# Graph attention passes: the destination terms' parts reach the look-up's operand by a small transfer per group in place of a copy on VectorE

## The chip, the cores and the metric

The kernel is one program on one core of a Trainium2 chip. The metric is device time in microseconds, as the median of several runs. Engines are named as the profile names them: PE is TensorE's matmul, PEld its weight load, DVE is VectorE, ACT is ScalarE, POOL is GpSimd, and SP is SyncE, which here only issues transfers.

## The reference, cut to what matters

The network has two graph attention layers, an attention block over the nodes, two layers that sum neighbours, and a linear layer, each with a residual. The change touches the two attention layers. There are 6250 nodes and 106250 edges sorted by destination; the first layer has two heads, the second one.

```python
el = jnp.einsum('nhd,hd->nh', z, a_l)
er = jnp.einsum('nhd,hd->nh', z, a_r)
e = el[src] + er[dst]
e = jnp.where(e > 0, e, NEG_SLOPE * e)
m = jax.ops.segment_max(e, dst, num_segments=num_nodes)
ex = jnp.exp(e - m[dst])
s = jax.ops.segment_sum(ex, dst, num_segments=num_nodes)
alpha = ex / s[dst]
msg = z[src] * alpha[:, :, None]
out = jax.ops.segment_sum(msg, dst, num_segments=num_nodes)
```

`er[dst]` and `m[dst]` must be known for each edge. The kernel holds them for each destination and looks them up with a one-hot matmul. That look-up is where the change lies.

## The kernel before, in words

Destinations are cut into 49 blocks of 128. A step is 128 edges of one block; eight steps (`GS`) are a group, and an attention pass handles 110 groups (`NG`). A pass is `edge_pass` with `attend` set: "e1" with two heads, "e2" with one. The engines run separate programs, in loops of four slots a turn, and meet only by semaphores.

In slot s, by engine:

- POOL (L903) gathers the 128 rows of each of eight steps with one indirect transfer a step, into a ring of four groups.
- ACT scales the one-hot matrices with the source terms (`mask`, L1146), and later the gathered rows with their weights (L1169).
- PE turns the masked one-hots (`flip`, L1082), looks up the destination terms of the group before (L1120), and sums the rows of the group before that (`sum_step`, L1097).
- DVE reduces the turned one-hots to a maximum for each destination and step (L976), copies the destination terms' parts for this group into `known` (L980), forms the bound on the score (`lifted`, L986), makes the next one-hots (L924), takes in the new rows' terms (L932), compares the places for the look-up (`pick_t`, L1001), runs the maximum through the steps (L1010), splits it into two bf16 parts in `known` (L1017, L1020), and adds the eight sums of the older group (`add`, L962), with the small score operations between these.
- SP loads the places of the group's edges, `dl_ring` (L914), as soon as the comparison of two groups before has freed the buffer.

The look-up multiplies a one-hot by `known`. `known` has two buffers, one a group in turn. It holds for each step 2 x heads columns, in three bf16 parts that are summed in PSUM: the destination terms (three parts) and the running maximum (two parts; the third stays zero). The three parts of all steps are made once before each pass, in `spread_attention` (L798 to L804), and lie in `er_parts`. PE starts the 24 small matmuls of a group after waiting for the maximum's parts (`max_set`), for `pick_t` (`dl_free`) and for the last reader of their result (`edge_read`); sums 3 to 7 of pass e1 follow them in PE's program, and DVE's fourth `add` waits for sum 3.

The copy that the change removes, and the operation behind it that waits for the reduction (L980 and L986):

```python
nc.vector.tensor_copy(known[:, r, :, :, 0:heads].rearrange("p i j h -> p i h j"),
                      core.er_parts[:, :, 0:heads, cols(gm, GS)])
dve.wait_ge(top_read, 2 * s)
nc.vector.scalar_tensor_tensor(
    lifted, top, core.low[:, 0:1], core.er_steps[:, 0:heads, cols(gm, GS)].rearrange("p h j -> p j h"),
    ALU.add, ALU.add).then_inc(lifted_set, 1)
```

Of the kernel before, what the change touches and what calls it, by code (L numbers as in the profile page):

```python
# [7 lines left out]
BF16 = mybir.dt.bfloat16  # L8
I32 = mybir.dt.int32
ALU = mybir.AluOpType  # L10
# [16 lines left out]
GS = 8  # L27
NG = -(-(-(-E // P) + NB) // GS)
RING = 4
# [727 lines left out]
                                    prod[:, 0:D].rearrange("p (h d) -> p h d", h=heads), AX.X, ALU.add)  # L757


def spread_attention(nc, core, heads, w2=None, vecs2=None):  # L760

    sb = core.work
    turned = sb[0:NB, 0:heads * P].rearrange("b (h p) -> b h p", h=heads)
    small = sb[:, 1024:1024 + 256]
    with ExitStack() as st:
        min_set, min_turned, min_all, min_spread, er_turned, er_copied, er_spread, w_in = sems(
            nc, st, "min_set min_turned min_all min_spread er_turned er_copied er_spread w2_in")
        block = st.enter_context(nc.Block())

        if w2 is not None:  # L770
            @block.sync
            def _(sp):
                load_attention(core, sp, w2, vecs2, core.w2_wide, w_in)

        @block.vector
        def _(dve):
            nc.vector.tensor_reduce(small[:, 0:1], core.el[:, 0:heads], AX.XY, ALU.min).then_inc(min_set, 1)
            dve.wait_ge(min_turned, 1)
            nc.vector.tensor_reduce(small[0:1, 1:2], core.bank(0, P)[0:1, :], AX.X, ALU.min).then_inc(min_all, 1)
            dve.wait_ge(min_spread, 1)  # L780
            nc.vector.tensor_scalar(core.low[:, 0:1], core.bank(1, 1), -1.0, None, ALU.add)
            nc.vector.tensor_scalar(core.low[:, 1:2], core.bank(1, 1), -1.0, 1.0, ALU.mult, ALU.add)
            dve.wait_ge(er_turned, heads)
            for h in range(heads):
                last = nc.vector.tensor_copy(turned[:, h], core.bank(2, heads * P)[0:NB, h * P:(h + 1) * P])
            last.then_inc(er_copied, 1)
            if w2 is not None:
                attention_columns(nc, core, dve, 1, core.w2_wide, w_in)
            er, parts = core.er_steps, core.er_parts
            for h in range(heads):  # L790
                dve.wait_ge(er_spread, h + 1)
                nc.vector.tensor_copy(core.er_steps[:, h].rearrange("p (a k) -> p a k", a=2),
                                      core.psum[:, 2048 + h * 1024:3072 + h * 1024]
                                      .rearrange("p (a k) -> p a k", a=2)[:, :, 0:SK // 2])

            rest = core.work[:, 2048:2048 + heads * SK].rearrange("p (h k) -> p h k", h=heads)
            dve.drain()
            nc.vector.tensor_copy(parts[:, 0, 0:heads], er[:, 0:heads])  # L798
            dve.drain()
            nc.vector.tensor_tensor(rest, er[:, 0:heads], parts[:, 0, 0:heads], ALU.subtract)  # L800
            dve.drain()
            nc.vector.tensor_copy(parts[:, 1, 0:heads], rest)
            dve.drain()
            nc.vector.tensor_tensor(parts[:, 2, 0:heads], rest, parts[:, 1, 0:heads], ALU.subtract)  # L804

        @block.tensor
        def _(pe):
            pe.wait_ge(min_set, 1)
            nc.tensor.transpose(core.bank(0, P)[0:1, :], small[:, 0:1], core.ident[:]).then_inc(min_turned, 1)
            for h in range(heads):  # L810
                nc.tensor.transpose(core.bank(2, heads * P)[0:NB, h * P:(h + 1) * P], core.er[:, h], core.ident[:])\
                    .then_inc(er_turned, 1)
            pe.wait_ge(min_all, 1)
            nc.tensor.matmul(core.bank(1, 1), core.ones[0:1, :], small[0:1, 1:2], start=True, stop=True).then_inc(min_spread, 1)
            pe.wait_ge(er_copied, 1)
            for h in range(heads):
                for a in range(2):
                    last = nc.tensor.matmul(core.bank(4 + 2 * h + a, SK // 2), turned[:, h],
                                            core.step_sel[:, a * (SK // 2):(a + 1) * (SK // 2)], start=True, stop=True)
                last.then_inc(er_spread, 1)  # L820


def edge_pass(nc, core, name, table, row, heads, attend):
# [15 lines left out]
    if attend:  # L839
        masked = take(G4 * P).rearrange("p (j h d) -> p j h d", j=GS, h=heads)  # L840
        weighted = take(2 * GS * heads * unit).rearrange("p (r j n) -> p r j n", r=2, j=GS)
        pick_t = take(GS * P).bitcast(BF16).rearrange("p (r j e) -> p r j e", r=2, j=GS)
        dl_ring = take(GS * P).bitcast(BF16).rearrange("p (r n) -> p r n", r=2)
        edge = take(10 * G4).rearrange("p (n j h) -> p n j h", n=10, j=GS)
        lift = take(RING * G4).rearrange("p (r j h) -> p r j h", r=RING, j=GS)
        run_max = take(2 * heads * (GS + 1)).rearrange("p (r h j) -> p r h j", r=2, h=heads)
        kept_max = take(heads * (2 * GS + 1)).rearrange("p (h j) -> p h j", h=heads)
        known = take(6 * G4).bitcast(BF16).rearrange("p (r i j n) -> p r i j n", r=2, i=3, j=GS)
        scale = take(RING * G4).rearrange("p (r j h) -> p r j h", r=RING, j=GS)
        top, lifted, slope, drop_a, drop, term, term_s, gap, gap_c, weight = (edge[:, n] for n in range(10))  # L850
        assert low <= AGG0
# [24 lines left out]
    with ExitStack() as st:  # L876
        names = ("idx_set pick_set terms_set masked_set turned_done top_read max_set edge_done gap_set "
                 "weight_set scale_set dl_free weighted_set lifted_set slope_set run_set part_set kept_set drop_set "
                 "fall_set term_set score_set edge_read").split()
        (idx_set, pick_set, terms_set, masked_set, turned_done, top_read, max_set, edge_done, gap_set,  # L880
         weight_set, scale_set, dl_free, weighted_set, lifted_set, slope_set, run_set, part_set, kept_set,
         drop_set, fall_set, term_set, score_set, edge_read) = sems(
            nc, st, " ".join(f"{name}_{x}" for x in names))

        rows_in = [core.stack.enter_context(nc.semaphore(f"{name}_rows_in{r}")) for r in range(RING)]
        sums_done = ring_sems(nc, st, f"{name}_sums_done", GS)
        added = ring_sems(nc, st, f"{name}_added", GS)
        dl_in = ring_sems(nc, st, f"{name}_dl_in", 2)
        block = st.enter_context(nc.Block())

        @block.gpsimd
# [16 lines left out]
        if attend:  # L908
            @block.sync
            def _(sp):  # L910
                def slot(s, c, t):

                    ge(sp, dl_free, s - 1)
                    sp.dma_start(dl_ring[:, c % 2],  # L914
                                 core.dl_rows.rearrange("k e -> (k e)")[cols(s, GS * P)].partition_broadcast(P))\
                        .then_inc(dl_in[c % 2], 16)
                unrolled(sp, NG, RING, slot, 4, 2)

        @block.vector
        def _(dve):  # L920
# [14 lines left out]
            def slot(s, c, t):  # L935
# [36 lines left out]
                if mid:  # L972

                    for a in range(2):
# [2 lines left out]
                            top.rearrange("p j h -> p (j h)")[:, a * (G4 // 2):(a + 1) * (G4 // 2)],  # L977
                            turned[:, (c - 1) % TURNED].rearrange("p (a n e) -> p a n e", a=2, e=P)[:, a], AX.X, ALU.max).then_inc(top_read, 1)

                    nc.vector.tensor_copy(known[:, r, :, :, 0:heads].rearrange("p i j h -> p i h j"),  # L980
                                          core.er_parts[:, :, 0:heads, cols(gm, GS)])
                    if r == 0:
                        nc.vector.tensor_copy(kept_max[:, :, 0:1], kept_max[:, :, 2 * GS:2 * GS + 1])

# [18 lines left out]
                if mid:  # L1003

                    reset = core.step_reset[:, cols(gm, GS)]
                    now = run_max[:, r, :, 1:GS + 1]
                    part = [known[:, r, i, :, heads:2 * heads].rearrange("p j h -> p h j") for i in range(2)]
                    dve.wait_ge(slope_set, s)
                    for h in range(heads):
                        nc.vector.tensor_tensor_scan(run_max[:, r, h, 1:GS + 1], reset, slope[:, :, h],  # L1010
                                                     run_max[:, 1 - r, h, GS:GS + 1], ALU.add, ALU.max)\
                            .then_inc(run_set, 1)
# [47 lines left out]
            if attend:  # L1060
                nc.vector.memset(run_max, 0.0)
                nc.vector.memset(kept_max, 0.0)
                nc.vector.memset(known, 0.0)
            nc.vector.tensor_copy(iota_ps, core.iota_col[:])
            dve.drain()
            select(0, 0, 0)
# [5 lines left out]
        def _(pe):  # L1072
# [13 lines left out]
            def slot(s, c, t):  # L1086
# [25 lines left out]
                if mid:  # L1112

                    pe.wait_ge(max_set, s)
                    pe.wait_ge(dl_free, s)

                    ge(pe, edge_read, s - 1)
                    for j in range(GS):
                        for i in range(3):
                            last = nc.tensor.matmul(at_edge[:, j], pick_t[:, (c + 1) % 2, j],  # L1120
                                                    known[:, (c + 1) % 2, i, j], start=(i == 0), stop=(i == 2))
                    last.then_inc(edge_done, 1)
                if old:
                    for j in range(first, GS):
# [1126 lines left out]
```

## Time and profile before

| | us |
|---|---|
| median of 3 runs | 5479.72 (5475.77 to 5483.09) |
| profiled execution, own time | 5489.49 |
| its span | 5487.6 |
| DVE busy | 3809.6 (69%) |
| PE busy | 3725.9 (68%) |
| POOL busy | 3513.6 (64%) |
| ACT busy | 2167.7 (40%) |

The shares are means over stages with different limits. The mean granted clock of TensorE over the span is 0.858. Pass e1 lies at about 186 to 1380 us of the span, pass e2 at about 1475 to 2605; the two `spread_attention` calls stand just ahead of them.

### The profile page before, as it was taken

How to read it: one execution, taken by the hardware profiler on the slowest of the kernel's cores; microseconds unless marked ns; L12 is line 12 of the kernel's file. 1: busy time of each engine (PE TensorE's matmuls, PEld its weight loads, DVE VectorE, ACT ScalarE, POOL GpSimd, SP SyncE). 2: the span in 40 equal slices, each digit the busy share in tenths (PEclk: the TensorE clock that was granted, in tenths of full speed). 3: DMA queues.
4: the chain of work that ended last, by engine and by line, in shares of the span. 5: the costliest groups of instructions: out<-in, count | busy, mean ns of one | idle time of the engine just before them, and what ended most of it. 6: DMA issues, size and time to landing. Idle time of an engine off the chain costs nothing. (4 is left out here: it accounts for less than half of the span.)

```text
span 5487.6 us, 85666 instructions
## 1 busy us (share of the span) xinstructions
PE 3725.9 (68%) x19039; PEld 2613.9 (48%) x19039; DVE 3809.6 (69%) x10932; ACT 2167.7 (40%) x7111; POOL 3513.6 (64%) x3746
## 2 busy tenths in 40 slices
PE   5566676776667776767787766666667666666658
PEld 3455555555444444444446444444445444444445
DVE  6699999999678888888776655555553555555556
ACT  0499999999265566565540000000003000000004
POOL 1477777776177777776530777777771777777762
PEclk7799999999799899999898888888777777788879
DMA  3344444444244444444205333333332333333332
GB/s 100 104 126 126 126 124 127 126 124 109 81 131 132 132 130 132 132 130 107 80 28 155 106 105 105 105 105 105 105 102 76 105 105 104 105 104 105 105 90 93
DMA packets 285828, 602.90 MB, mean 110 GB/s; under 512 B 70680, under 2 KB 143702, under 8 KB 285735
## 3 DMA queue, kind: packets, MB, share of 16 engines
q0 software_dynamic: 169600, 466.20, 31.3%
q1 hardware_dynamic: 102714, 122.83, 7.6%
q10 hardware_dynamic: 13420, 12.85, 0.7%
q8 instruction: 32, 0.52, 0.0%
q14 instruction: 62, 0.50, 0.0%
HBM read 555.40 MB, written 46.21 MB: 110 GB/s over the span
## 5 line engine op out<-in xcount | busy, mean ns | idle before, releaser
L903 POOL DMA_INDIRECT work<-rows_gat,idx_ring x1760 | 1668.0, 948 | 827.7 <-issue 508.6
L1829 POOL DMA_INDIRECT work<-rows_gin,gin_idx x1764 | 1671.0, 947 | 798.5 <-issue 674.9
L1947 PE MATMUL psum<-work,hot 128*128 128x257 f32 (+1 forms) x3528 | 1259.3, 519 | 803.3 <-DMA work<-rows_gin,gin_idx 402.8
L1888 DVE SCALAR_TENSOR_TENSOR arena<-arena,step_same,psum 128x257 f32 (+1 forms) x1764 | 849.5, 482 | 950.5 <-PE psum L1947 735.7
L1947 PEld LDWEIGHTS psum<-work,hot 128*128 128x128 f32 x3528 | 878.5, 264 | 1152.1 <-issue 575.1
L1097 PE MATMUL psum<-arena,hot 128*128 128x258 f32 (+1 forms) x3520 | 1072.5, 432 | 243.6 <-DVE arena L962 181.8
L962 DVE SCALAR_TENSOR_TENSOR arena<-arena,psum 128x129 f32 (+1 forms) x2640 | 951.2, 389 | 126.9 <-PE psum L1097 55.4
L1146 ACT ACTIVATE arena<-hot,arena 128x128 f32<-128x128 f32 x2640 | 793.6, 387 | 478.3 <-DVE arena L932 436.8
L1097 PEld LDWEIGHTS psum<-arena,hot 128*128 128x128 f32 x3520 | 645.9, 206 | 534.7 <-DVE arena L962 308.5
L1169 ACT ACTIVATE arena<-work,arena 128x129 f32<-128x129 f32 (+1 forms) x2640 | 891.9, 425 | 11.1
L1082 PE MATMUL psum<-ident,arena 128*128 128x128 f32 x2640 | 432.3, 309 | 406.8 <-DVE arena L976 255.0
L1082 PEld LDWEIGHTS psum<-ident,arena 128*128 128x128 f32 x2640 | 328.1, 157 | 541.5 <-issue 312.3
L2028 ACT ACTIVATE arena<-psum,er_steps 128x128 f32 (+1 forms) x196 | 61.4, 364 | 1113.3 <-PE psum L1985 557.4
L976 DVE TENSOR_REDUCE arena<-psum 128x8 f32<-128x1024 f32 (+1 forms) x440 | 399.6, 950 | 5.9 <-issue 3.1
L1840 DVE TENSOR_TENSOR hot<-psum,step_dst 128x1152 f32<-128x1152 f32 x196 | 264.3, 1349 | 11.6 <-issue 11.5
L924 DVE TENSOR_TENSOR hot<-psum,step_dst 128x1024 f32<-128x1024 f32 x220 | 268.7, 1221 | 0.2
L1120 PEld LDWEIGHTS psum<-arena 128*128 128x128 bf16 x5280 | 156.8, 97 | 160.0 <-DVE arena L1020 144.6
L1120 PE MATMUL psum<-arena 128*128 128x4 bf16 (+1 forms) x5280 | 166.7, 164 | 92.2 <-DVE arena L1020 91.8
L2013 ACT ACTIVATE er_steps<-psum 128x256 f32<-128x256 f32 x98 | 36.3, 371 | 456.6 <-PE psum L1970 448.1
L932 DVE TENSOR_SCALAR arena<-work,low 128x16 f32<-128x16 f32 (+1 forms) x220 | 66.5, 302 | 190.3 <-DMA work<-rows_gat,idx_ring 190.3
L2012 ACT ACTIVATE er_parts<-psum 1x128 f32<-1x128 f32 x49 | 13.0, 266 | 392.0 <-PE psum L1972 392.0
L1985 PE MATMUL psum<-er_steps,er_parts 128*128 128x128 f32 x784 | 122.5, 290 | 5.1 <-ACT er_steps L2013 5.1
(317 smaller groups left out, 3618.1 us busy)
## 6 DMA issues: line engine op xcount, KB each, us to landing
arena<-dl_rows SPq DMA_DIRECT2D x220, 256.0 KB
work<-rows_gin,gin_idx POOLq DMA_INDIRECT x1764, 2.8
work<-rows_gat,idx_ring POOLq DMA_INDIRECT x1760
rows_gat<-work SPq DMA_DIRECT2D x49, 130.0 KB, 2.0
rows_gat<-work SPq DMA_DIRECT2D x49, 129.0 KB, 2.3
rows_gin<-arena ACTq DMA_DIRECT2D x49, 128.5 KB, 3.8
x_rows<-arena SPq DMA_DIRECT2D x49, 128.0 KB, 1.7
work<-x_rows SPq DMA_DIRECT2D x49, 128.0 KB, 3.9
```

The costliest lines, as they stand in the source:

```text
L903: nc.gpsimd.indirect_dma_start(ring[:, c, j], None, table, bass.IndirectOffsetOnAxis(ap=idx_ring[:, c, j:j + 1], axis=0)).then_inc(rows_in ...
L924: nc.vector.tensor_tensor(pick[:, q], iota_ps.unsqueeze(1).to_broadcast([P, GS, P]), core.step_dst[:, cols(g, GS)].unsqueeze(2).to_broadca ...
L962: nc.vector.scalar_tensor_tensor(own, own, keep, sums(j)[:, h * unit:(h + 1) * unit], ALU.mult, ALU.add).then_inc(added[j], 1)
L976: nc.vector.tensor_reduce(top.rearrange("p j h -> p (j h)")[:, a * (G4 // 2):(a + 1) * (G4 // 2)], turned[:, (c - 1) % TURNED].rearrange(" ...
L1082: last = nc.tensor.transpose(turned[:, c % TURNED, n * P:(n + 1) * P], masked[:, j, h], core.ident[:])
L1097: nc.tensor.matmul(sums(j), pick[:, (c - 2) % RING, j], rhs, start=True, stop=True)\
L1120: last = nc.tensor.matmul(at_edge[:, j], pick_t[:, (c + 1) % 2, j], known[:, (c + 1) % 2, i, j], start=(i == 0), stop=(i == 2))
L1146: last = nc.scalar.activation(masked[:, j, h], pick[:, q, j], ACT.Copy, scale=lift[:, q, j, h:h + 1])
L1169: last = nc.scalar.activation(weighted[:, r, j, h * unit:(h + 1) * unit], ring[:, (c - 2) % RING, j, h * unit:(h + 1) * unit], ACT.Copy, s ...
L1829: nc.gpsimd.indirect_dma_start(ring[:, c, j], None, table, bass.IndirectOffsetOnAxis(ap=idx_ring[:, c, j:j + 1], axis=0)).then_inc(rows_in ...
L1888: nc.vector.scalar_tensor_tensor(own, own, same[:, j:j + 1], sums(j), ALU.mult, ALU.add)\
L1947: nc.tensor.matmul(sums(j), pick[:, c % 2, j], ring[:, c, j], start=True, stop=True)\
```

## The change

`er_parts` is laid out by group (`edge_parts`: group, part, step, head), so that what a group needs is one run of bytes in each partition, 96 bytes with two heads and 48 with one. `known` gets a dimension ahead of the parts: half 0 is the destination terms, half 1 the maximum's parts. For each group SP, behind the load of the places, waits until the look-up that last used the buffer is done (`edge_done`), and issues a transfer from `er_parts` into half 0. PE waits for its landing (`known_in`) ahead of the look-up, and reads two short runs in place of one. The copy on DVE is gone. The first transfers wait for the zeroing of `known`. In `spread_attention` the split into three parts is done head by head, since the results now lie a step of `heads` elements apart.

```diff
+def edge_parts(core, heads):
+
+    flat = core.er_parts[:].rearrange("p i h k -> p (i h k)")
+    return flat[:, 0:3 * heads * SK].rearrange("p (g i j h) -> p g i j h", i=3, j=GS, h=heads)
...
-            er, parts = core.er_steps, core.er_parts
+            er = core.er_steps[:, 0:heads].rearrange("p h (g j) -> p h g j", j=GS)
+            groups = edge_parts(core, heads)
+            parts = [groups[:, :, i].rearrange("p g j h -> p h g j") for i in range(3)]
...
-            nc.vector.tensor_copy(parts[:, 0, 0:heads], er[:, 0:heads])
-            dve.drain()
-            nc.vector.tensor_tensor(rest, er[:, 0:heads], parts[:, 0, 0:heads], ALU.subtract)
-            dve.drain()
-            nc.vector.tensor_copy(parts[:, 1, 0:heads], rest)
-            dve.drain()
-            nc.vector.tensor_tensor(parts[:, 2, 0:heads], rest, parts[:, 1, 0:heads], ALU.subtract)
+            for h in range(heads):
+                nc.vector.tensor_copy(parts[0][:, h], er[:, h])
+            dve.drain()
+            for h in range(heads):
+                nc.vector.tensor_tensor(rest[:, h], er[:, h], parts[0][:, h], ALU.subtract)
+            dve.drain()
+            for h in range(heads):
+                nc.vector.tensor_copy(parts[1][:, h], rest[:, h])
+            dve.drain()
+            for h in range(heads):
+                nc.vector.tensor_tensor(parts[2][:, h], rest[:, h], parts[1][:, h], ALU.subtract)
...
-        known = take(6 * G4).bitcast(BF16).rearrange("p (r i j n) -> p r i j n", r=2, i=3, j=GS)
+        known = take(6 * G4).bitcast(BF16).rearrange("p (r a i j h) -> p r a i j h", r=2, a=2, i=3, j=GS)
...
+                    ge(sp, edge_done, s - 1)
+                    sp.dma_start(known[:, c % 2, 0].rearrange("p i j h -> p (i j h)"),
+                                 edge_parts(core, heads).rearrange("p g i j h -> p (g i j h)")[:, cols(s, 3 * G4)])\
+                        .then_inc(known_in[c % 2], 16)
+                sp.wait_ge(known_clear, 1)
...
-                    nc.vector.tensor_copy(known[:, r, :, :, 0:heads].rearrange("p i j h -> p i h j"),
-                                          core.er_parts[:, :, 0:heads, cols(gm, GS)])
...
-                    part = [known[:, r, i, :, heads:2 * heads].rearrange("p j h -> p h j") for i in range(2)]
+                    part = [known[:, r, 1, i].rearrange("p j h -> p h j") for i in range(2)]
...
+                    pe.wait_ge(known_in[(c + 1) % 2], (turn(t, c, 1, RING) * (RING // 2) + (c - 1) % RING // 2 + 1) * 16)
                     for j in range(GS):
                         for i in range(3):
-                            last = nc.tensor.matmul(at_edge[:, j], pick_t[:, (c + 1) % 2, j],
-                                                    known[:, (c + 1) % 2, i, j], start=(i == 0), stop=(i == 2))
+                            last = nc.tensor.matmul(at_edge[:, j].rearrange("p (a h) -> p a h", a=2), pick_t[:, (c + 1) % 2, j],
+                                                    known[:, (c + 1) % 2, :, i, j], start=(i == 0), stop=(i == 2))
```

DVE's program in the loop of pass e1 before, from the second half of the reduction to the next one-hots (ISA and REGISTER_ALU are register instructions of the engine's sequencer):

```order
L976 TENSOR_REDUCE arena<-psum 128x8 [waits e1_turned_done]
L980 ISA
L980 COPY arena<-er_parts 128x3x2x8
L985 REGISTER_ALU
L986 ISA [waits e1_top_read]
L986 SCALAR_TENSOR_TENSOR arena<-arena,low,er_steps 128x16
L924 ISA
L924 TENSOR_TENSOR hot<-psum,step_dst 128x1024
```

The same place of the changed kernel:

```order
L995 TENSOR_REDUCE arena<-psum 128x8 [waits e1_turned_done]
L1002 REGISTER_ALU
L1003 ISA [waits e1_top_read]
L1003 SCALAR_TENSOR_TENSOR arena<-arena,low,er_steps 128x16
L943 ISA
L943 TENSOR_TENSOR hot<-psum,step_dst 128x1024
```

The copy and its register instruction are gone; the operation behind it, with its wait for the reduction and a register instruction of its own, stays.

PE's program around the look-up in the loop of pass e1 before (L1097 is a sum, L1120 the look-up):

```order
L1096 REGISTER_ALU [waits e1_added5]
L1097 MATMUL psum<-arena,hot 128x258 [waits e1_weighted_set]
L1120 MATMUL psum<-arena 128x4 [waits e1_edge_read,e1_dl_free,e1_max_set]
L1120 MATMUL psum<-arena 128x4 x23
L1097 MATMUL psum<-arena,hot 128x258 [waits e1_added0]
```

The same place of the changed kernel, in three of a turn's four slots:

```order
L1113 REGISTER_ALU [waits e1_added5]
L1114 MATMUL psum<-arena,hot 128x258 [waits e1_weighted_set]
L1135 ISA [waits e1_edge_read,e1_dl_free,e1_max_set]
L1138 MATMUL psum<-arena 128x4 [waits e1_known_in1]
L1138 MATMUL psum<-arena 128x4 x23
L1114 MATMUL psum<-arena,hot 128x258 [waits e1_added0]
```

The wait for the maximum's parts now sits on a register instruction, which works out the value that `known_in` must reach; only behind it does the first matmul of the look-up stand. In the third slot of a turn the register holds the value already, and the first matmul carries all the waits.

SP's program in the loop of pass e1, changed kernel (before, the L927 rows stood there alone, as L914):

```order
L927 ISA [waits e1_dl_free]
L927 DMA arena<-dl_rows 128x1024
L932 ISA [waits e1_edge_done]
L932 DMA arena<-er_parts 128x48
L927 ISA [waits e1_dl_free]
```

Each load of the places now stands behind a wait for a look-up and a second transfer.

## Rows read from the trace of the kernel before

**Rows 1.** Windows over pass e1 and pass e2: busy us (instructions) of each engine.
```profile
core 0: us, PE busy (x) PEld busy (x) DVE busy (x) ACT busy (x) POOL busy (x), PEclk, DMA share, GB/s
186.00:1380.00 1194.00, 815.52 (x6144) 605.35 (x6144) 1097.06 (x3893) 1086.94 (x3840) 832.39 (x880) 0.93 0.45 122
...
1475.00:2605.00 1130.00, 781.61 (x5277) 502.55 (x5278) 894.48 (x2915) 665.69 (x2089) 835.62 (x880) 0.91 0.47 129
```

**Rows 2.** Waits of DVE in pass e1: who for whom, us, times, longest.
```profile
DVE arena L962 <- PE psum L1097: 48.9, 144, 1.7
DVE arena L932 <- DMA work<-rows_gat,idx_ring: 35.7, 12, 10.8
```

**Rows 3.** Waits of DVE in pass e2.
```profile
DVE arena L932 <- DMA work<-rows_gat,idx_ring: 154.6, 109, 10.4
```

**Rows 4.** Windows: four groups of e1 undisturbed, and four behind a late gather.
```profile
640.56:681.40 40.84, 27.73 (x224) 19.97 (x224) 39.76 (x143) 39.53 (x141) 30.24 (x33) 1.00 0.48 130
722.26:768.79 46.53, 34.33 (x224) 26.73 (x224) 40.65 (x143) 39.80 (x140) 31.80 (x35) 0.82 0.43 120
```

**Rows 5.** Timeline of DVE in a group of pass e1: start us, us, engine, line.
```profile
713.28 1.21 DVE L976 TENSOR_REDUCE arena<-psum 128x8 f32<-128x1024 f32 x1
714.41 0.27 DVE L980 COPY arena<-er_parts 128x48 bf16 x1
714.64 0.24 DVE L986 SCALAR_TENSOR_TENSOR arena<-arena,low,er_steps 128x16 f32<-128x16 f32 x1
```

**Rows 6.** Timeline of DVE in a group of pass e2.
```profile
1701.96 1.28 DVE L976 TENSOR_REDUCE arena<-psum 128x4 f32<-128x512 f32 x2
1703.15 0.17 DVE L980 COPY arena<-er_parts 128x24 bf16 x1
...
1703.37 0.23 DVE L986 SCALAR_TENSOR_TENSOR arena<-arena,low,er_steps 128x8 f32<-128x8 f32 x1
```

**Rows 7.** Timeline of pass e1: the maximum's second part, and the look-up that waits.
```profile
717.56 0.20 DVE L1020 TENSOR_TENSOR arena<-arena 128x16 bf16<-128x16 f32 x1
...
717.82 0.10 PEld L1120 LDWEIGHTS psum<-arena 128*128 128x128 bf16 x1 [1.27 <-DVE arena L1020]
```

**Rows 8.** Timeline of pass e1: add 3, and sum 6 behind a register instruction.
```profile
719.52 0.34 DVE L962 SCALAR_TENSOR_TENSOR arena<-arena,psum 128x129 f32 x1
...
719.98 0.19 PEld L1097 LDWEIGHTS psum<-arena,hot 128*128 128x128 f32 x1 [0.40 <-issue]
```

**Rows 9.** Timeline of DVE in the first `spread_attention`, two heads.
```profile
177.00 2.08 DVE L792 COPY er_steps<-psum 128x896 f32<-128x896 f32 x2
179.15 1.09 DVE L798 CAST er_parts<-er_steps 128x1792 bf16<-128x1792 f32 x1
180.32 2.02 DVE L800 TENSOR_TENSOR work<-er_steps,er_parts 128x1792 f32<-128x1792 f32 x1
...
183.59 2.02 DVE L804 TENSOR_TENSOR er_parts<-work,er_parts 128x1792 bf16<-128x1792 f32 x1
```

**Rows 10.** Timeline of DVE in the second `spread_attention`, one head.
```profile
1470.72 0.63 DVE L798 CAST er_parts<-er_steps 128x896 bf16<-128x896 f32 x1
1471.43 1.09 DVE L800 TENSOR_TENSOR work<-er_steps,er_parts 128x896 f32<-128x896 f32 x1
```

**Rows 11.** The copy of line 980 in pass e1, then e2: ns least/median/most.
```profile
L980 DVE COPY arena<-er_parts x110: 258/269/275, 211.5 to 1372.4; 128x48 bf16 x104, 128x48 bf16<-128x48 bf16 x6
...
L980 DVE COPY arena<-er_parts x110: 171/174/177, 1498.5 to 2593.7; 128x24 bf16 x104, 128x24 bf16<-128x24 bf16 x6
```

**Rows 12.** DMA: the queue that SP issues to, and a small load's us to landing.
```profile
q1 hardware_dynamic: 102714, 122.83, 7.6%
...
er_steps<-L_gnn_g SPq DMA_DIRECT2D x3, 1.0 KB, 3.0
```

More of the change, by code:

```diff
@@ L794, in _ @@
                                       .rearrange("p (a k) -> p a k", a=2)[:, :, 0:SK // 2])
-            rest = core.work[:, 2048:2048 + heads * SK].rearrange("p (h k) -> p h k", h=heads)
+            rest = core.work[:, 2048:2048 + heads * SK].rearrange("p (h g j) -> p h g j", h=heads, j=GS)
             dve.drain()
-            nc.vector.tensor_copy(parts[:, 0, 0:heads], er[:, 0:heads])
+            for h in range(heads):
+                nc.vector.tensor_copy(parts[0][:, h], er[:, h])
             dve.drain()
-            nc.vector.tensor_tensor(rest, er[:, 0:heads], parts[:, 0, 0:heads], ALU.subtract)
+            for h in range(heads):
+                nc.vector.tensor_tensor(rest[:, h], er[:, h], parts[0][:, h], ALU.subtract)
             dve.drain()
-            nc.vector.tensor_copy(parts[:, 1, 0:heads], rest)
+            for h in range(heads):
+                nc.vector.tensor_copy(parts[1][:, h], rest[:, h])
             dve.drain()
-            nc.vector.tensor_tensor(parts[:, 2, 0:heads], rest, parts[:, 1, 0:heads], ALU.subtract)
+            for h in range(heads):
+                nc.vector.tensor_tensor(parts[2][:, h], rest[:, h], parts[1][:, h], ALU.subtract)
         @block.tensor
@@ L878, in edge_pass @@
                  "weight_set scale_set dl_free weighted_set lifted_set slope_set run_set part_set kept_set drop_set "
-                 "fall_set term_set score_set edge_read").split()
+                 "fall_set term_set score_set edge_read known_clear").split()
         (idx_set, pick_set, terms_set, masked_set, turned_done, top_read, max_set, edge_done, gap_set,
          weight_set, scale_set, dl_free, weighted_set, lifted_set, slope_set, run_set, part_set, kept_set,
-         drop_set, fall_set, term_set, score_set, edge_read) = sems(
+         drop_set, fall_set, term_set, score_set, edge_read, known_clear) = sems(
             nc, st, " ".join(f"{name}_{x}" for x in names))
@@ L888, in edge_pass @@
         dl_in = ring_sems(nc, st, f"{name}_dl_in", 2)
+        known_in = ring_sems(nc, st, f"{name}_known_in", 2)
         block = st.enter_context(nc.Block())
@@ L1062, in _ @@
                 nc.vector.memset(kept_max, 0.0)
-                nc.vector.memset(known, 0.0)
+                nc.vector.memset(known, 0.0).then_inc(known_clear, 1)
             nc.vector.tensor_copy(iota_ps, core.iota_col[:])
```

## The prediction

> **What bounds the kernel now.** I read the stages first. The windows [rows 1] give pass e1 1194 us with DVE busy for 1097 of them and ACT for 1087, and pass e2 1130 us with DVE at 894 and POOL at 836. The change can act in these two and in the short stage ahead of each.
>
> In pass e1 an undisturbed stretch of four groups takes 40.84 us, 10.21 a group, of which DVE is busy 39.76 [rows 4]. DVE sets the pace. Its remaining 0.27 us a group is mostly one wait: its `add` for a sum of PE, 144 times, 48.9 us in all [rows 2]. This is a round trip: DVE makes the second part of the maximum, PE answers with the look-up and then sum 3, and DVE waits for that sum. So DVE's pace contains PE's answer, and whatever lengthens the answer lengthens the group.
>
> In pass e2 DVE waits for gathered rows in 109 of 110 groups, 154.6 us [rows 3]. POOL issues 880 gathers there, 0.95 us each with a pause between [rows 1], and nothing that DVE or PE saves makes them come sooner. Pass e2 should not move.
>
> **The change, part by part.** The sum is made against the profiled execution, 5489.5 us of its own (span 5487.6 and 1.9 around it). That lies 9.8 above the median of 5479.72. Differences are added to the median in the end.
>
> *The copy goes.* It takes 0.269 us in e1, 110 times [rows 11], or 29.6 us if all of that came back. But look where it stands [rows 5]. The reduction ends at 714.49. The copy starts at 714.41, inside the reduction's tail, and ends at 714.68. The next operation, `lifted`, starts at 714.64, before the copy has ended, 0.15 after the reduction. It reads the reduction's result, so it waits for its semaphore, and a register instruction stands between the wait and it, as the order of DVE shows. In e2 [rows 6] the copy is over at 1703.32, 0.05 ahead of `lifted`, which starts 0.13 after the reduction's end at 1703.24. Whether the copy ends early or late, `lifted` starts at the same 0.13 to 0.15: the copy is covered by the wait for the reduction. The cover stays, and nothing fills it. Bounds: nothing, and 0.27 a group. I take 0.01 a group, half of the 0.02 between the two passes: **-1.1 us**.
>
> *PE's answer gets a register instruction.* In three of four slots of the loop, the wait for the maximum's second part now sits on a register instruction, and the look-up's first weight load stands behind it. The loop has 26 turns, so 78 slots. What a wait costs directly: the second part ends at 717.76 and the weight load starts at 717.82, 0.06 [rows 7]. What it costs through a register instruction: add 3 ends at 719.86, and the weight load of the sum that waits for it in this way starts at 719.98, 0.12 [rows 8]. The step adds 0.06 to a chain that DVE waits for in every undisturbed group, so nothing hides it: 78 x 0.06 = **+4.7 us**. Queued behind it on PE are sums 3 to 7, and DVE's adds 3 to 7 wait for those. Bounds: nothing, if the step is dealt with ahead of the wait, and 0.12 in all 110 groups, 13 us. In e2 the same step falls into the slack before the next gather. The split operand (two short runs in place of one) I put at nothing: the 24 matmuls are as many as before.
>
> *The transfer.* SP issues it after the look-up of one slot, for the look-up of two slots later: two groups, 20.4 us. A small load of SP landed in 3.0 [rows 12]. The load of the places now stands behind that wait; it goes out when the look-up of a slot is done and no longer at the comparison shortly ahead of it in the same slot, and is needed two groups later. Both have slack several times their need. The queue's packets take 7.6% of 16 engines' span over 102714 packets [rows 12], 65 ns each; 128 more a group are 0.5 us of each DMA engine's 10.2, against a share of 0.48 in use [rows 4]. The gathers on POOL's queue share the engines, but the new packets follow the look-up and not the last gather of a group. Nothing is added.
>
> *The split into parts, ahead of each pass.* It is serial on DVE, and the pass waits for it. In the first call the four operations run from 179.15 to 185.61, 6.46 us [rows 9]. They become eight of 896 elements, and six of these write bf16 values 4 bytes apart in place of a solid run. Subtractions of 896 take 1.09, solid casts 0.63 [rows 10]; a pair of 1.09 takes 2.08 together [rows 9]. If strided casts fall to the subtraction's rate, the call is four pairs and three gaps of 0.07: 8.5, or +2.1. In the second call (runs of eight solid values) two casts between 0.63 and 1.09 give 0 to +0.9; I take 0.5. Together **+2.6 us**. Low end: casts keep their rate, a pair 1.16 for 1.09, in all +0.3. High end: the copy in e1 wrote 48 values 8 bytes apart in 269 ns, in e2 24 solid ones in 174 [rows 11], 4 ns for each further value; 896 at that price are 3.6 us an instruction, six are 21.8 where 4.2 stood: +17.6 (+18.5 with the second call). I take the value near the low end because it rests on rows of the same length; the copy's difference of 24 values also holds its start.
>
> The Trainium skill, "VectorE: DVE Perf Modes", What auto-detection actually checks, has a one-source operation within SBUF run two elements a cycle when its outermost dimensions are even, whatever the step. By that rule the casts stay at 0.63, this term is +0.3, and the sum is 2.3 lower; no run here shows a strided cast of this length.
>
> Sum: -1.1 + 4.7 + 2.6 = **+6.2 us**. On the profiled execution that is 5495.7, on the median **5485.9**. The three runs shown span 0.13%; I call 0.2%, 11 us, what a measurement can tell from no change. The forecast is no change that can be told, a little on the slow side.
>
> **The rivals.**
>
> *Faster: DVE gets the copy's time back.* DVE is busy 97% of a group in e1, and the copy occupies it for 0.27. If the pipeline held up what follows, all 29.6 would return: 5479.7 - 29.6 + 7.3 = 5457.4. Rows 5 and 6 speak against it, since `lifted` does not wait for the copy's end. It decides from 0.17 us a group on (18.7 saved against 7.3 added).
>
> *Slower: narrow strided writes in the split.* At 4 ns a value the first call costs +17.6: 5479.7 - 1.1 + 4.7 + 0.5 + 17.6 = 5501.4. For it: the copy's two forms [rows 11]. Against: that copy is short. It passes the 11 us from about 2 ns a value on (six instructions of 1.84 us).
>
> *Slower: TensorE's clock.* Behind a late gather four groups took 46.53 us in place of 40.84, at a mean granted clock of 0.82 in place of 1.00 [rows 4], a mixture of 2.4 and 1.2 GHz; DVE, and with it PE, had stood still for gathered rows before it, one of 12 such waits in e1 [rows 2]. The change makes PE wait a little longer in 78 groups. Each stretch more of that kind costs up to 5.7: one puts the time at 5491.6, two at 5497.3. One fewer gives it back. Against: PE's idle time grows by 0.06 in 10.2.
>
> *Nothing happens.* If the register step is dealt with ahead of the wait, the sum is +1.5: 5481.2.
>
> **How the numbers follow.** The forecast has 0.46, the copy's return 0.10, strided writes 0.20, the clock 0.15, nothing 0.09. Faster is the first rival, 0.10; within 0.2% are the forecast and the last, 0.55; slower are the two in the middle, 0.35. The likeliest case alone gives 5480 (no register step) to 5494 (13 for 4.7). The range goes from 5472, which takes the smaller part of the copy's return and one clock stretch fewer, to 5504, which takes in strided writes and two clock stretches; below it the full return is left out.
>
> **What would show it.** Right: DVE without the copy, and `lifted` still 0.13 to 0.15 after the reduction; PE's look-up 0.12 after the second part in three of four slots; DVE's wait for sum 3 longer by as much; undisturbed groups of e1 at about 10.25; e2 at 1130; the first split at about 8.5. Wrong: groups of e1 near 10.0, so that the copy counted; a split above 12 us; PE or DVE waiting for a DMA into the look-up's operand; more stretches below full clock in e1.

## The result, and the profile after

| | us |
|---|---|
| before, median of 20 runs | 5485.86 (5475.77 to 5497.22) |
| changed, median of 20 runs | 5494.23 (5479.99 to 5504.84) |
| ratio | 1.0015, 95% interval 1.0008 to 1.0022 |
| profiled execution of the changed kernel, its span | 5492.93, 5491.1 |

The change costs 0.15%, 8.2 us (4.4 to 12.1): inside the 0.2% forecast as no change that can be told, on the side forecast. With 20 runs of each the interval lies above 1, so the small loss is real. The median lies 8.3 above the forecast 5485.9, of which 6.1 are the kernel before, whose median rose as more runs came in.

The windows of the changed kernel: four undisturbed groups of pass e1, and the two passes over the stretches of [rows 1].

```profile
560.26:601.34 41.08, 27.73 (x224) 19.98 (x224) 39.39 (x140) 39.54 (x141) 28.96 (x32) 1.00 0.47 127
186.00:1380.00 1194.00, 808.33 (x6136) 597.59 (x6137) 1082.76 (x3769) 1085.25 (x3834) 832.50 (x880) 0.93 0.45 124
1475.00:2605.00 1130.00, 786.72 (x5264) 499.44 (x5264) 888.94 (x2806) 662.75 (x2083) 834.53 (x880) 0.90 0.47 129
```

Four groups take 41.08 in place of 40.84 [rows 4], and DVE is busy for 39.39 of them in place of 39.76. DVE has less to do and the group is longer. The loop has 26 turns of four groups: 26 x 0.24 = 6.2 us. The waits of DVE in pass e1, which answer to [rows 2], and in pass e2, which answer to [rows 3]:

```profile
DVE arena L981 <- PE psum L1114: 51.6, 144, 1.3
DVE arena L951 <- DMA work<-rows_gat,idx_ring: 36.6, 13, 10.7
DVE arena L1003 <- DVE arena L995: 3.3, 22, 0.2
```

```profile
DVE arena L951 <- DMA work<-rows_gat,idx_ring: 146.6, 110, 10.9
```

The third row is new: `lifted` now stands idle for the reduction, where the copy used to fill that time. It starts no earlier. The first row has grown by 2.7 us only, but it sums groups at either clock. In undisturbed groups alone, DVE's idle time ahead of its adds is 1.06 us in four groups where 0.84 stood (medians of each of the four slots, added up). The timeline of DVE in a group of pass e1, which answers to [rows 5], and of that group's second part and look-up, which answers to [rows 7]:

```profile
540.78 1.21 DVE L995 TENSOR_REDUCE arena<-psum 128x8 f32<-128x1024 f32 x1
...
542.12 0.23 DVE L1003 SCALAR_TENSOR_TENSOR arena<-arena,low,er_steps 128x16 f32<-128x16 f32 x1
```

```profile
545.12 0.19 DVE L1037 TENSOR_TENSOR arena<-arena 128x16 bf16<-128x16 f32 x1
...
545.43 0.24 PEld L1138 LDWEIGHTS psum<-arena 128*128 128x128 bf16 x7 [1.33 <-issue]
```

The reduction ends at 541.99 and `lifted` starts 0.13 later, as before. The second part takes 0.19 where it took 0.20, and the weight load follows 0.12 to 0.13 behind its end where 0.06 stood. By medians over each of the four slots of the loop: 53 ns in every slot before; 135, 53, 130 and 154 now. The slot that kept 53 is the one without a register instruction. Last, the first split, which answers to [rows 9], and the queue of [rows 12]:

```profile
179.48 1.24 DVE L807 CAST er_parts<-er_steps 128x896 bf16<-128x896 f32 x2
180.80 2.10 DVE L810 TENSOR_TENSOR work<-er_steps,er_parts 128x896 f32<-128x896 f32 x2
182.97 1.24 DVE L813 CAST er_parts<-work 128x896 bf16<-128x896 f32 x2
184.28 2.25 DVE L816 TENSOR_TENSOR er_parts<-work,er_parts 128x896 bf16<-128x896 f32 x2
```

```profile
L807 DVE CAST er_parts<-er_steps x3: 627/673/685, 179.5 to 1475.6; 128x896 bf16<-128x896 f32 x3
```

```profile
q1 hardware_dynamic: 134394, 124.87, 7.9%
```

The split runs from 179.48 to 186.53, 7.05 us in place of 6.46. The middle fence has the least, median and most ns of the first cast: the two strided ones of the first call take 0.67 and 0.69 us, overlapping a little, and the solid one of the second call 0.63. SP's queue moved 31680 packets more, 144 for each of 220 groups.

### The profile page after: what moved, and what is told of

Read it like the earlier page. It is cut to its first block and busy times, and to the rows that moved or that the text cites. A ratio compares the mean times of both kernels' runs of the same rounds, so it can differ in the third digit from the quotient of the medians.

```text
span 5491.1 us, 85892 instructions
## 1 busy us (share of the span) xinstructions
PE 3734.1 (68%) x19039; PEld 2610.9 (48%) x19039; DVE 3790.5 (69%) x10716; ACT 2167.5 (39%) x7111; POOL 3513.3 (64%) x3746
```

## The experiments

Theory: pass e1 pays for PE's register instruction, through DVE's wait for sum 3; the copy was free and the transfer is. Rivals: the transfer, the clock, the copy. Four undisturbed groups are read from a window at full clock, as the 40.84 and 41.08 above. Ratios are to the kernel before, run beside each (medians 5485.86 to 5492.06).

| run | four groups, us | whole, ratio (95%) |
|---|---|---|
| changed | 41.08 | 1.0015 (1.0008 to 1.0022) |
| e11 changed again | 41.06 | 1.0014 (1.0004 to 1.0023) |
| e3 register step alone | 41.11 | 0.9997 (0.9986 to 1.0008) |
| e4 layout alone | 40.76 | 0.9997 (0.9988 to 1.0007) |
| e2 no copy | 40.91 | 1.0004 (0.9995 to 1.0013) |
| e7 copy of one value | 40.85 | 1.0000 (0.9991 to 1.0009) |
| e12 copy twice | 40.92 | 1.0006 (0.9997 to 1.0015) |
| e1 wait moved ahead | 40.92 | 1.0016 (1.0008 to 1.0025) |
| e6 one semaphore | 40.81 | 1.0017 (1.0006 to 1.0028) |
| e5 transfer twice | 41.06 | 0.9992 (0.9983 to 1.0001) |
| e9 register step twice | 41.42 | 1.0051 (1.0037 to 1.0064) |
| e8 layout, sum 3 ahead | 39.8 (single groups) | 0.9975 (0.9962 to 0.9989) |
| e10 changed, sum 3 ahead | 39.9 (single groups) | 0.9995 (0.9979 to 1.0010) |

### The parts alone

*Register step.*

```diff
 ge(pe, edge_read, s - 1)
+pe.wait_ge(dl_in[(c + 1) % 2], (turn(t, c, 1, RING) * (RING // 2) + (c - 1) % RING // 2 + 1) * 16)
 for j in range(GS):
```

> The kernel before with one more wait on PE ahead of the look-up, on the load of the places, whose value comes from a register as the changed kernel's does; it is always met by then, since DVE has read that load before. Copy, layout and DMAs stay as before. Theory: from the second part's end to the first weight load 0.13 to 0.15 us in three of four slots in place of 0.053, groups longer by 0.06 to 0.08, the whole 5 to 8 us up, 1.0009 to 1.0015. Rival (a wait that is already met costs nothing): 0.053 in all slots, 1.0000.

```profile
643.91:685.02 41.11, 27.73 (x224) 19.97 (x224) 39.78 (x143) 39.52 (x141) 30.23 (x33) 1.00 0.45 129
```

```profile
669.84 0.20 DVE L1020 TENSOR_TENSOR arena<-arena 128x16 bf16<-128x16 f32 x1
...
670.18 0.22 PEld L1121 LDWEIGHTS psum<-arena 128*128 128x128 bf16 x6 [1.35 <-issue]
```

The first row is the window, the others the timeline of one group: the second part ends at 670.04 and the weight load comes 0.14 later. A wait that is always met by then makes four groups 0.27 longer, and DVE's idle time ahead of its adds in four groups goes from 0.84 to 1.10. The mechanism is shown for undisturbed groups. The whole, expected 5 to 8 us up, did not rise.

*Layout.*

```diff
-known = take(6 * G4).bitcast(BF16).rearrange("p (r i j n) -> p r i j n", r=2, i=3, j=GS)
+known = take(6 * G4).bitcast(BF16).rearrange("p (r a i j h) -> p r a i j h", r=2, a=2, i=3, j=GS)
```

with the copy, the two parts and the look-up's operand written in it.

> The kernel before with the new layout of the look-up's operand alone: the copy stays on DVE, the split ahead of the pass as before. Theory: the second part takes 0.186 us in place of 0.204 in pass e1, since it writes values 4 bytes apart and no longer 8, the look-up's matmuls keep 25.1 ns from one to the next, groups shorter by 0.02, the whole 2 us down, 0.9993 to 1.0000. Rival (the split operand lengthens the look-up): a pitch above 26 ns in pass e1, 24 ns or more a group, the whole 1.0000 to 1.0010.

```profile
642.48:683.24 40.76, 27.74 (x224) 19.98 (x224) 39.71 (x144) 39.53 (x141) 30.29 (x33) 1.00 0.45 130
```

As expected: four groups are 0.08 shorter, because the second part takes 186 ns in place of 204 (medians), and the look-up's matmuls keep 25 ns from one to the next in pass e1 (median). In pass e2 the distance rose from 25 to 26, and pass e2 grew no longer (first to last reduction 1094.4 us, 1095.8 before).

*No copy, and a copy of one value.*

```diff
-nc.vector.tensor_copy(known[:, r, :, :, 0:heads].rearrange("p i j h -> p i h j"),
-                      core.er_parts[:, :, 0:heads, cols(gm, GS)])
```

> The kernel before without the copy of line 980, nothing in its place; this leaves out the destination terms in the look-up, whose half of the operand is never filled. Theory (the copy is covered by the wait for the reduction): lifted still starts 0.13 to 0.15 us after the reduction's end, undisturbed groups at 10.21 us, the whole within 2 us of the kernel before, 1.0000 (0.9996 to 1.0004). Rival (the copy's time comes back and something else of the change ate it): 0.27 us a group in pass e1, 110 times, the whole 0.9946; a half of it would be 0.9973.

```profile
643.75:684.66 40.91, 27.72 (x224) 19.97 (x224) 39.43 (x139) 39.52 (x141) 30.30 (x33) 1.00 0.45 130
```

```profile
648.15 0.44 DVE L1008 TENSOR_TENSOR_SCAN arena<-step_reset,arena 128x8 f32<-128x8 f32 x2
...
658.37 0.37 DVE L1008 TENSOR_TENSOR_SCAN arena<-step_reset,arena 128x8 f32<-128x8 f32 x2
```

`lifted` still starts 0.13 to 0.15 after the reduction. Nothing comes back; four groups even take 0.07 more. All of it is in one slot of the loop, 10.24 in place of 10.19 (medians). There the two scans take 0.44 where the next slot has 0.37 (the second fence, the timeline of two neighbouring groups), and an add later in the group comes 0.05 late. Neither reads the copy. The next run asks whether the place in DVE's program does it, with one instruction in the copy's place that does next to nothing.

```diff
+nc.vector.tensor_copy(spare[:, 2 * r:2 * r + 1], core.low[:, 0:1])
```

> The kernel before with the copy of line 980 replaced by a copy of one value a partition into spare room; this leaves out the destination terms in the look-up. Without the copy one slot of four became 0.05 us longer, with a first scan 0.07 us longer and an add 0.05 us longer than in the other slots, which the copy cannot touch. If that comes from where the instructions stand in DVE's stream, a copy of one value puts them back: scans of 0.23 us in all slots, four undisturbed groups at 40.85 us, the whole 0.9995 to 1.0005. If it comes from the copy's work (its 0.27 us, or its writes), the groups stay at 40.91 and the whole at 1.0004 or above.

```profile
645.96:686.81 40.85, 27.72 (x224) 19.97 (x224) 39.61 (x144) 39.52 (x141) 30.25 (x33) 1.00 0.45 130
```

```profile
650.36 0.43 DVE L1010 TENSOR_TENSOR_SCAN arena<-step_reset,arena 128x8 f32<-128x8 f32 x2
```

The groups went back to 40.85, as expected for the place; the scans, which I had named as the sign, did not (0.43), so the scan was not the step that counted. What in the stream causes it stays open.

Beside 40.84 the parts are +0.27, -0.08 and +0.07, together +0.26; all of them together, the changed kernel, measured +0.24. In undisturbed groups the change is the sum of its parts.

*The copy twice*, the second into spare room, to see where the cover ends.

> The kernel before with the copy of line 980 issued a second time into spare room. One copy cost the groups nothing, since lifted starts 0.13 to 0.15 us after the reduction's end in any case. Copies on DVE follow one another at about 0.11 us (line 980 to line 983); one more ends 0.1 to 0.2 us later, where in one slot of four the cover is already used up. Theory (the cover is some 0.15 us long): lifted starts 0.15 to 0.30 us after the reduction, four groups 40.9 to 41.4, the whole 1.0002 to 1.003. Rival (DVE does it at no cost behind the reduction): lifted at 0.13 to 0.15, groups at 40.85, the whole 1.0000.

```profile
666.68 0.27 DVE L981 COPY arena<-er_parts 128x48 bf16 x1
666.79 0.29 DVE L983 COPY arena<-er_parts 128x48 bf16 x1
666.90 0.18 DVE L986 COPY arena<-arena 128x2 f32<-128x2 f32 x1
666.97 0.23 DVE L989 SCALAR_TENSOR_TENSOR arena<-arena,low,er_steps 128x16 f32<-128x16 f32 x1
```

In the two slots that also have the small copy of line 986 `lifted` starts 0.20 after the reduction, in the others 0.14 and 0.15 (medians). So one 48-value copy fits the cover everywhere, and two and a small one don't. The groups grew by 0.08, nearly all in the slot that the missing copy lengthened too; the other slot with a late `lifted` grew by 0.01.

### The step taken back

The wait ahead of the others, so that its register instruction is done before the wait for the second part:

```diff
+pe.wait_ge(known_in[(c + 1) % 2], (turn(t, c, 1, RING) * (RING // 2) + (c - 1) % RING // 2 + 1) * 16)
 pe.wait_ge(max_set, s)
 pe.wait_ge(dl_free, s)
 ge(pe, edge_read, s - 1)
-pe.wait_ge(known_in[(c + 1) % 2], (turn(t, c, 1, RING) * (RING // 2) + (c - 1) % RING // 2 + 1) * 16)
```

> The changed kernel with PE's wait for the transfer moved ahead of its waits for the maximum's second part and for the places; it falls on the register instruction, which now stands before the wait for the second part and no longer behind it. Theory (the register instruction behind that wait is what the change costs in pass e1): from the second part's end to the look-up's first weight load 0.05 us in all four slots of the loop, where the changed kernel has 0.13, 0.05, 0.13 and 0.15; the second part stays at 0.186 us (0.204 before); four undisturbed groups 40.75 to 40.80 us, against 41.07 in the changed kernel and 40.85 before; the whole 5 to 9 us under the changed kernel, between 0.9993 and 1.0005 of the kernel before. Rival (the transfers themselves, or a stretch more at the lower clock, cost the time): weight load and groups may get shorter, but the whole stays at 1.0015; and if the register instruction is not the delay, the weight load stays at 0.13.

```profile
518.05:558.97 40.92, 27.68 (x224) 20.03 (x224) 39.36 (x139) 39.52 (x141) 30.21 (x33) 1.00 0.48 131
```

```profile
680.84 0.19 DVE L1037 TENSOR_TENSOR arena<-arena 128x16 bf16<-128x16 f32 x1
...
681.10 0.18 PEld L1138 LDWEIGHTS psum<-arena 128*128 128x128 bf16 x4 [1.26 <-issue]
```

The weight load came at 0.07 in all four slots and the groups fell to 40.92, a little above the 40.75 to 40.80 expected, which had counted neither the missing copy's 0.07 nor the 0.02 a slot by which the weight load still comes later than the 0.053 before. The whole, expected 5 to 9 us down, did not fall. A second way has no PE wait at all: the transfer is counted on the semaphore of the places' load, for which DVE waits anyway.

```diff
-    .then_inc(known_in[c % 2], 16)
+    .then_inc(dl_in[c % 2], 16)
...
-dve.wait_ge(dl_in[c % 2], (t * (RING // 2) + c // 2 + 1) * 16)
+dve.wait_ge(dl_in[c % 2], (t * (RING // 2) + c // 2 + 1) * 32)
```

> The changed kernel with the transfer counted on the semaphore of the places' load, for which DVE waits anyway, and PE's wait for the transfer gone. Theory: the second part's end to the weight load 0.053 us in all four slots, four undisturbed groups 40.82 us: 40.85 before, 0.095 less for the layout, 0.06 more for the missing copy, as the runs with one part each showed. By the undisturbed groups alone the whole would be 1.000 (0.9995 to 1.0005). Rival (the run with the wait moved ahead had groups of 40.93 and still came out at 1.0016, so something outside the undisturbed groups costs the missing copy 4 to 6 us): 1.0008 to 1.0016.

```profile
652.02:692.83 40.81, 27.73 (x224) 19.98 (x224) 39.38 (x140) 39.53 (x141) 30.28 (x33) 1.00 0.47 130
186.00:1380.00 1194.00, 836.89 (x6068) 630.82 (x6069) 1074.16 (x3728) 1080.87 (x3816) 832.60 (x880) 0.89 0.45 124
```

40.81, as the sum of parts says, and still 1.0017, just above the rival's range. The second row shows where this execution lost: its mean granted clock over pass e1 is 0.89, against 0.93 before [rows 1]. By the clock records of the two traces, TensorE was granted 1.2 GHz for 251 of these 1194 us, against 178 before, and 2.4 GHz for the rest.

### The suspects doubled

The transfer issued twice, PE waiting for both:

> The changed kernel with its transfer issued a second time into spare room, PE waiting for both. If the transfers cost time (their packets beside the gathers, or SP's queue), the second one costs as much again: the whole goes from 1.0015 to 1.002 or 1.003, with longer waits of DVE for gathered rows in pass e2. Theory (the transfer is free, the cost is the register instruction behind the wait for the second part): four undisturbed groups of pass e1 stay at 41.07 us, first to last reduction of pass e2 at 1095 us, the whole between 1.0008 and 1.0022.

```profile
641.98:683.04 41.06, 27.72 (x224) 19.97 (x224) 39.36 (x139) 39.51 (x141) 30.29 (x33) 1.00 0.49 132
```

```profile
DVE arena L955 <- DMA work<-rows_gat,idx_ring: 152.1, 110, 10.8
```

The same groups, and a whole that is not longer but shorter, 0.9992. In pass e2 DVE waited 152.1 us for gathered rows (second fence; 154.6 before [rows 3], 146.6 in the changed kernel), and from the first reduction to the last the pass took 1096.5 us, 1095.9 in the changed kernel. A transfer that costs time would have added it: that rival falls. The shorter whole goes with the clock: these 11 executions had a mean granted clock of 0.861, the 20 of the changed kernel 0.858. Times of one kernel follow that number: the changed kernel's fastest execution was 5479.99 at 0.864, its slowest 5504.84 at 0.855, and a line through all 20 falls by 1.9 us for each 0.001.

A second register instruction behind the same wait:

```diff
 pe.wait_ge(known_in[(c + 1) % 2], (turn(t, c, 1, RING) * (RING // 2) + (c - 1) % RING // 2 + 1) * 16)
+pe.wait_ge(dl_in[(c + 1) % 2], (turn(t, c, 1, RING) * (RING // 2) + (c - 1) % RING // 2) * 16)
```

> The changed kernel with a second register instruction behind the wait for the second part: one more wait of PE, on the load of the places, with a value from a register that was met two groups earlier. Undisturbed groups: the first such instruction made four groups 0.26 us longer (41.11 where it stood alone, 40.85 without), so a second should give 41.25 to 41.40 where the changed kernel has 41.07. If the groups alone made the time, the whole would be 5 to 9 us up on the changed kernel, 1.0024 to 1.0032 of the kernel before. If longer groups mean less time at the lower clock in pass e1 (135 us in the changed kernel's profile, 170 to 227 in two with groups of 40.8), part comes back: low-clock time at or under 135 us and the whole 1.0005 to 1.0022.

```profile
994.46:1035.88 41.42, 27.71 (x224) 20.00 (x224) 39.41 (x139) 39.51 (x141) 31.05 (x33) 1.00 0.49 128
186.00:1380.00 1194.00, 831.96 (x6048) 623.33 (x6048) 1070.21 (x3720) 1074.63 (x3801) 833.02 (x880) 0.90 0.46 124
```

```profile
676.05 0.19 DVE L1037 TENSOR_TENSOR arena<-arena 128x16 bf16<-128x16 f32 x1
...
676.48 0.20 PEld L1139 LDWEIGHTS psum<-arena 128*128 128x128 bf16 x5 [1.45 <-issue]
```

The weight load now comes at 0.24, and four groups are 0.34 longer than in the changed kernel, 8.8 us over the pass. The whole rose by 0.36% of 5488.6, 20 us, to a ratio above both that I had expected. So the idea that longer groups mean less time at the lower clock fell: pass e1 stands at 0.90. Here the clock fell in nine places that follow no wait of DVE for gathered rows; in the kernel before in two, in the changed kernel in none. What the trace shows of TensorE ahead of them is the wait before the look-up, 1.45 us idle here and 1.27 before [rows 7]. That wait alone doesn't sort the runs: e4 and e6, with 1.25 us idle there (medians), have six and four such places.

The changed kernel itself, beside these:

> The changed kernel as it is, beside the others. Four undisturbed groups 41.07 us again. If the 0.15% come from the groups and the split (6.2 and 0.6 us), the whole is 1.0008 to 1.0016; if they come from how often the clock falls in an execution, it can lie anywhere from 0.999 to 1.002, and times follow the mean granted clock of the execution at about 2 us for each 0.001, as the executions so far do.

```profile
562.74:603.80 41.06, 27.73 (x224) 19.98 (x224) 39.36 (x139) 39.50 (x141) 28.98 (x32) 1.00 0.46 127
```

1.0014, with groups of 41.06, and a mean granted clock of 0.858 over these executions as over those of the kernel before beside them. So the 0.15% are the kernel's, and here no lower clock is needed for them.

### The chain itself

If DVE pays only because it waits for what stands behind the look-up, then PE doing sum 3 ahead of it takes the wait away.

```diff
-first = 5 - heads
+first = 4
```

> The kernel before with the new layout alone, and PE doing sum 3 ahead of the look-up in pass e1 and no longer behind it. Theory (what DVE waits for in a group is the chain second part, look-up, sum 3): sum 3 no longer belongs to it, DVE's 0.2 us for sum 3 goes, four undisturbed groups 40.0 to 40.2 us in place of 40.76, the whole 0.9960 to 0.9980, less what longer waits for late rows take back. Rival: sum 3 holds the look-up back, or the wait goes over to sum 4 behind the look-up: groups at 40.7 to 41.2, the whole 0.999 to 1.002.

```profile
680.07:689.95 9.88, 7.04 (x56) 4.91 (x56) 9.85 (x38) 9.85 (x36) 7.01 (x8) 1.00 0.42 121
186.00:1380.00 1194.00, 872.33 (x6160) 659.09 (x6160) 1097.86 (x3915) 1089.11 (x3852) 833.98 (x880) 0.87 0.44 123
```

In an undisturbed group DVE is busy for 9.85 of 9.88 us (first row): the wait for sum 3 is gone. Such groups are the smaller part, though; pass e1 runs at a mean clock of 0.87 (second row), and 74 of 109 groups hold a stretch at the lower clock. The medians of single slots at full clock (9.90, 9.97, 10.05, 9.84) sum to 39.8, 1.04 less than before; times 26 turns that would be 27 us, and 0.25% of 5492, 14 us, arrived. It is faster than both kernels of this study, by 0.11% at least.

> The changed kernel with sum 3 ahead of the look-up in pass e1. With the copy on VectorE that order took DVE's wait for sum 3 away (undisturbed groups at 39.7 to 39.8 us for four, the whole 0.9975). Theory (the register instruction costs only because DVE waits for what stands behind the look-up): it costs nothing here, four groups 39.7 to 39.9 and the whole 0.996 to 0.999. Rival (the cost sits elsewhere: the transfer, the missing copy): groups at 40.0 or more, the whole 0.9985 to 1.0005.

The same order in the changed kernel: weight loads still 135, 54, 130 and 154 ns behind the second part, and groups of 10.03, 9.95, 10.05 and 9.86, 39.9 in all, so the register instruction, off DVE's chain, costs the groups 0.1 or less. The whole, expected at 0.996 to 0.999, is 0.9995 with a wide interval: its 11 executions go from 5461.51 at a clock of 0.855 to 5502.36 at 0.836.

## Why the prediction was right, and which steps were not

*The bound.* Right: DVE's pace in pass e1 contains PE's answer. e3 lengthens the answer alone and the group follows; e8, and e10 in the changed kernel, cut the tie, and in e8 an undisturbed group falls to DVE's busy time.

*The copy goes, -1.1.* It was covered, as argued from [rows 5], and the cover was not shortened at all. The term's sign was wrong: e2 shows +0.07 a turn, 1.8 us, and e7 takes it back with an instruction that copies one value. The price of a missing instruction was no part of my bounds, which began at nothing.

*The register step, +4.7.* The mechanism holds; the size was off. I took the difference between two rows, 0.06; it is 77 to 101 ns by slot, and four groups grow by 0.27 (e3), 7.0 us over 26 turns. That lies between the forecast and my upper bound of 13.

*The split operand, nothing; one effect not foreseen.* The matmuls kept their distance. But the new layout halves the step at which the maximum's parts are written, and the second part on the chain is 18 ns faster: -0.08 a turn, -2.1 us.

*The split into parts, +2.6.* It measured +0.6: the first call 7.05 for 6.46, the second 3.67 as before (first start to last end). I had let strided casts fall to 1.09; one takes 0.67 to 0.69 and a pair 1.24, beside 0.63 for the solid cast of [rows 10]. The low end of my bounds, +0.3, was the nearest. The Trainium skill, "VectorE: DVE Perf Modes", What auto-detection actually checks, asks no step of one for a single source at two elements a cycle, only both tensors in SBUF and their outermost dimensions even or equal. The trace agrees but for the 0.04 to 0.06 us by which a strided cast is longer. The rival of narrow strided writes falls with it; I had taken its price from a copy of 48 values.

*The transfer, nothing; pass e2 unmoved.* Shown by e5, for the time; I had counted 128 packets a group, and the queue has 144 more. From the first reduction to the last pass e2 took 1095.8 before and 1095.9 after (1497.3 to 2593.1, and 1502.3 to 2598.2).

Sum: 7.0 + 1.8 - 2.1 + 0.6 = 7.3 by the parts, 6.2 + 0.6 = 6.8 by the changed kernel's own groups, against 6.2 forecast and 8.2 (4.4 to 12.1) measured. Errors of +2.3 and +2.9 in two terms and of -2.0 and -2.1 in two others nearly cancelled. The sum came out better than its terms, and that was luck.

*The clock rival, 0.15.* No stretch more was needed: pass e1 has 0.93 in the profile of either kernel (0.92 in the changed kernel's second one, e11), and over the executions of e11 and of the kernel before beside it the mean is the same 0.858. But I had priced it too small as a matter of measuring. It moves single executions of one kernel by 25 us, and whole kernels too: e3 has the changed kernel's groups and came out at 0.9997, e1 and e6 have groups within 0.08 of those before and came out at 1.0016 and 1.0017.

**What stays open.** The parts add up in undisturbed groups, and their sum fits the whole for the changed kernel, e2, e4, e7 and e12. For e1, e3, e5, e6 and e9 the whole lies 6 to 12 us off that sum, for e8 13 and for e10 21, and the one thing seen to differ is how often the clock falls. The difference arises in pass e1: the first reduction of pass e2 came at 1497.3 before, at 1508.3 in e1 and at 1513.8 in e6, and from there to the last one no run took less than 1093.7 or more than 1097.4.

An estimate puts a price on it: 2 us, rounded from the 1.9 above, for each 0.001 by which a run's mean granted clock lies under that of the kernel before beside it, added to the sum of the parts.

| run | clock, run and before | parts, us | with the clock | measured (95%) |
|---|---|---|---|---|
| e1 | 0.8562, 0.8573 | 2.7 | 4.9 | 8.8 (4.4 to 13.7) |
| e3 | 0.8594, 0.8573 | 7.0 | 2.9 | -1.6 (-7.7 to 4.4) |
| e5 | 0.8610, 0.8570 | 6.3 | -1.7 | -4.4 (-9.3 to 0.5) |
| e6 | 0.8546, 0.8570 | -0.2 | 4.6 | 9.3 (3.3 to 15.4) |
| e9 | 0.8518, 0.8576 | 15.7 | 27.2 | 28.0 (20.3 to 35.1) |
| e10 | 0.8448, 0.8576 | -23.8 | 1.6 | -2.7 (-11.5 to 5.5) |
| e8 | 0.8448, 0.8570 | -27.0 | -2.8 | -13.7 (-20.9 to -6.0) |

All but e8 come inside their intervals; e8 lost less than its clock would say. Which property of the program sets the clock, these runs don't say: the mean was 0.858 to 0.861 in the runs with one register instruction behind the wait, 0.855 to 0.858 in those with none, and 0.852 with two (e8 and e10 left aside). So it isn't shown that the register step alone makes the 0.15%, only that it is the largest of the parts (0.27, -0.08, 0.07) that make the 0.24 us in four groups.

## What to carry to other kernels

Before removing a short instruction from a busy engine, look at when its successor starts: if that waits for a semaphore of an earlier instruction, the short one can be free, as the copy was here, and what replaces it may not be: the transfer cost nothing, the wait on PE did. Where a wait with a computed value is added, look at which constant waits stand ahead of it in the program, since here the register instruction landed behind them in three slots of four; and price it against the chain that the busiest engine waits for. For effects of a tenth of a per cent read undisturbed stretches at full clock, because the whole answers as much to the clock as to the edit.

## What was not expected of the hardware

- One DVE instruction less lengthened a distant part of the loop by 0.05 us in one slot of four, and an instruction that copies one value undid it (40.91, 40.85).
- Executions of one kernel, e10, spread by 41 us with the mean granted clock of TensorE (5461.51 at 0.855, 5502.36 at 0.836), and e8, whose undisturbed groups were 2.6% shorter, kept half of the gain.
